# Graph attention on 4096 nodes: two x groups transposed at once, some ScalarE copies given to VectorE, row 0 in rising block order

## What was changed

TensorE transposes x groups 0 and 1 before it projects group 0, and group 2 before it projects group 1; group 1 uses another PSUM place. The transposes of the two weight matrices come after the projection of group 1, and VectorE copies them, not ScalarE, whose first work is now the signs. Their loads, and those of the combining weights and biases, are issued by SyncE behind the first x and adjacency loads, where ScalarE issued them at the start. For groups 1, 3 and 5 VectorE copies the low part of the transposed unit rows. Row 0 goes through its pairs of blocks from the lowest up, and the others from the highest down, as before. The first two units' similarities are issued between the last unit transposes; the first exponentials come ahead of the last copy of unit rows, and the fused weights' products and copies come later, in other PSUM banks. Without change are the arithmetic and the work per unit.

```diff
...
@@ -195,18 +195,18 @@
 
 
 
-        def pair_of(k):
-            return UNITS - 1 - k % UNITS
+        def pair_of(s, k):
+            return k if s == 0 else UNITS - 1 - k
...
@@ -241,15 +241,15 @@
 
             return [tile for tile, r in halves_packed(s, c, k) if r == 1]
 
-        VALUE_ORDER = [0] + list(range(NS - 1, 0, -1))
-
         def value_groups(k):
 
-            return [(at, g) for at, g in enumerate(VALUE_ORDER)
-                    if (g // 2 == pair_of(k) if g else k == 0)]
-
-        def values_split(k):
-            return sum(len(value_groups(i)) for i in range(k + 1))
+            return [2 * pair_of(0, k), 2 * pair_of(0, k) + 1]
...
@@ -288,23 +288,39 @@
                 sp.dma_start_transpose(words[:, tile // SUB, :, tile % SUB * P:(tile % SUB + 1) * P],
                                        row_words[:, tile % 2, :]).then_inc(words_in[tile % 2], 16)
 
+            def rows(w):
+                return w.rearrange("(k p) d -> p k d", p=P)
+
             stage_x(0, 0)
             stage_x(1, 1)
             load_adj(0, 0)
+            stage_x(2, 0)
             load_adj(0, 1)
-            for g in range(2, NS):
+            for dst, w in ((wself_in, w_self), (wnb_in, w_nb)):
+                sp.dma_start(dst, rows(w)).then_inc(w_in, 16)
+            stage_x(3, 1)
+            next_adj(0, 0)
+            sp.dma_start(wcomb_in, rows(w_comb)).then_inc(wc_in, 16)
+            for i, b in enumerate((b_self, b_nb)):
+                for k in range(KD):
+                    sp.dma_start(bcol[:, KD * i + k:KD * i + k + 1],
+                                 b[k * P:(k + 1) * P].rearrange("(p o) -> p o", o=1)).then_inc(wc_in, 16)
+            sp.dma_start(bcomb_in, b_comb.rearrange("(o d) -> o d", o=1).broadcast_to([P, D])).then_inc(wc_in, 16)
+            for g in range(4, NS):
                 stage_x(g, g % 2)
-                next_adj((g - 2) // 2, g % 2)
+                next_adj((g - 3) // 2, (g - 1) % 2)
                 if g % 2:
-                    move_words((g - 3) // 2)
-            for r in range(2):
-                next_adj(NS // 2 - 1, r)
+                    move_words((g - 5) // 2)
+            next_adj(SUB - 2, 1)
+            next_adj(SUB - 1, 0)
+            move_words(SUB - 2)
+            next_adj(SUB - 1, 1)
             move_words(SUB - 1)
 
             def load_mirror(s, c, k):
 
                 for kk in mirrored(s, k):
-                    b = 2 * pair_of(k) + kk
+                    b = 2 * pair_of(s, k) + kk
                     user = last_mirror(s, c, k)
                     if user:
                         sp.wait_ge(masked, unit_at(*user) + 1)
...
+                    b = 2 * pair_of(s, k) + kk
                     if b > s:
                         sp.wait_ge(lows, computed_before(s, c, k) + 1)
+                        if s == 1 and c == 0:
+                            sp.wait_ge(kept_done[b], 16 * NC)
                         sp.dma_start(kept[s, :, b, ds(c, 1), :, :, :].rearrange("t o p h n -> p t (o h n)"),
                                      exps_split[:, k % 2, kk, :, :, :].rearrange("p t h n -> p t (h n)")).then_inc(
                                          kept_done[b], 16)
@@ -437,11 +455,13 @@
 
             def transpose_x(g, odd):
 
-                since(pe, xt_copied, g)
+                if g != 1:
+                    since(pe, xt_copied, g)
                 pe.wait_ge(staged[odd], 8 * (g - odd) + 16)
+                base = 3072 if g == 1 else 0
                 for t in range(SUB):
                     for k in range(KD):
-                        at = (t * KD + k) * P
+                        at = base + (t * KD + k) * P
                         last = nc.tensor.transpose(ps_flat[:, at:at + P],
                                                    x_stage[odd][:, t, k * P:(k + 1) * P], ident32[:])
                 last.then_inc(xt_done, 1)
@@ -461,6 +481,7 @@
 
                 pe.wait_ge(unit_done, g + 1)
                 since(pe, ut_copied, g)
+                since(pe, ul_copied, g // 2)
                 dst = ps_flat[:, 3072:4096].bitcast(f16)
                 for h in range(2):
...
@@ -471,66 +492,81 @@
                 last.then_inc(ut_done, 1)
 
             transpose_x(0, 0)
+            transpose_x(1, 1)
             project(0, 0)
+            transpose_x(2, 0)
+            project(1, 1)
             pe.wait_ge(w_in, 16 * 2)
             transpose_weights(6, wself_in)
             transpose_weights(7, wnb_in)
-            transpose_x(1, 1)
-
             pe.wait_ge(w_tc, 3)
-
-            def two_groups(i):
-                for odd in range(2):
-                    g = 2 * i + 1 + odd
-                    transpose_x(g + 1, odd)
-                    project(g, 1 - odd)
-                    transpose_unit(g - 1)
-
-            for i in range(NS // 2 - 1):
-                two_groups(i)
+            transpose_unit(0)
+
+            for g in range(2, NS - 1):
+                transpose_x(g + 1, (g + 1) % 2)
+                project(g, g % 2)
+                transpose_unit(g - 1)
             project(NS - 1, 1)
-            transpose_unit(NS - 2)
-
-            pe.wait_ge(max_laid, 1)
-            pe.wait_ge(wh_copied, NS)
-            nc.tensor.matmul(ps[:, 5, 0:P], ones32[:], diag_max[:], start=True, stop=True).then_inc(max_spread, 1)
-
-            def fuse_weights(i, wT):
-
-                for kd in range(KD):
+
+            def spread_max():
+
+                pe.wait_ge(max_laid, 1)
+                pe.wait_ge(wh_copied, NS)
+                nc.tensor.matmul(ps[:, 5, 0:P], ones32[:], diag_max[:], start=True, stop=True).then_inc(max_spread, 1)
+
+            def fuse_weights(i, wT, kds=range(KD)):
+
+                for kd in kds:
                     for km in range(KD):
-                        last = nc.tensor.matmul(ps[:, 2 + i, kd * D:(kd + 1) * D], wT[:, km, kd * P:(kd + 1) * P],
+                        last = nc.tensor.matmul(ps[:, 4 + 2 * i, kd * D:(kd + 1) * D], wT[:, km, kd * P:(kd + 1) * P],
                                                 wcomb_in[:, KD * i + km, :], start=(km == 0), stop=(km == KD - 1))
-                last.then_inc(fused, 1)
+                if kd == KD - 1:
+                    last.then_inc(fused, 1)
 
             def sum_bias():
 
                 pe.wait_ge(bc_done, 1)
+                pe.wait_ge(all_max, 1)
                 for k in range(2 * KD):
-                    last = nc.tensor.matmul(ps[:, 4, 0:D], bcast[:, k, :], wcomb_in[:, k, :],
+                    last = nc.tensor.matmul(ps[:, 5, D:2 * D], bcast[:, k, :], wcomb_in[:, k, :],
                                             start=(k == 0), stop=(k == 2 * KD - 1))
                 last.then_inc(bias_summed, 1)
 
-            pe.wait_ge(wc_in, 16 * 6)
-            fuse_weights(0, wselfT)
-            transpose_unit(NS - 1)
-            fuse_weights(1, wnbT)
-
...
+            def similarities(s, c, k, some=None):
...
+                for kk in some or kks:
...
-                last.then_inc(sims, 1)
+                if some is None or kks[-1] in some:
+                    last.then_inc(sims, 1)
+
+            pe.wait_ge(xt_copied, NS)
+            pe.wait_ge(ut_copied, 2)
+            pe.wait_ge(ul_copied, 1)
+            similarities(0, 0, 0, [0])
+            transpose_unit(NS - 2)
+            spread_max()
+            similarities(0, 0, 0, [1])
+            pe.wait_ge(wc_in, 16 * 6)
+            fuse_weights(0, wselfT, [0])
+            transpose_unit(NS - 1)
+            pe.wait_ge(ut_copied, 4)
+            pe.wait_ge(ul_copied, NS // 2 - 1)
+            similarities(0, 0, 1)
+            fuse_weights(0, wselfT, [1])
+            pe.wait_ge(ut_copied, NS)
+            fuse_weights(1, wnbT)
+            sum_bias()
 
...
@@ -539,8 +575,8 @@
...
-                    pe.wait_ge(vl_done, values_split(k))
-                rows = [values[:, NC * (2 * pair_of(k) + kk) + c, :] for kk in range(2)]
+                    pe.wait_ge(vl_done, 2 * (k + 1))
...
@@ -572,18 +608,13 @@
 
             def attention_tile(s):
 
-                if s == 0:
-                    pe.wait_ge(ut_copied, NS)
                 for c in range(NC):
                     for q in range(UNITS):
-                        if s == 0 and c == 0 and q == 1:
+                        if s > 0 or c > 0 or q > 1:
+                            similarities(s, c, q)
+                        if s == 0 and c == 0 and q == LEAD:
 
                             pe.wait_ge(fused_copied, 2)
-                        similarities(s, c, q)
-                        if s == 0 and c == 0 and q == 1:
-                            sum_bias()
-                        if s == 0 and c == 0 and q == LEAD:
-
                             pe.wait_ge(bias_done, 1)
                         attend_behind(s, c, q)
 
@@ -689,23 +720,7 @@
 
         @block.scalar
         def _(act):
-            def rows(w):
-                return w.rearrange("(k p) d -> p k d", p=P)
```

(149 more changed lines are left out.)

2 lines of the change are left out of this document (1 added, 1 removed).

## What the kernel has to compute

```python
# x (4096, 256) f32, adj (4096, 4096) int32, W (256, 256)
Wh = x @ W.T
norms = norm(Wh, axis=1)
sim = Wh @ Wh.T / (norms * norms.T + 1e-8)
alpha = softmax(where((adj > 0) | eye, sim, -inf), axis=1)
x = layernorm(x + alpha @ Wh)

mask = adj > 0
agg = mask @ x / max(sum(mask, axis=1), 1)
combined = concat([x @ W_self + b_self, agg @ W_nb + b_nb])
x = layernorm(x + relu(combined @ W_comb + b_comb))
```

## Baseline

| what | value |
|---|---|
| time, median of 3 runs | 881.73 us (880.97 to 882.5) |
| the profiled execution: time, span | 886.36 us, 884.6 us |
| TensorE busy | 849.1 us (96%) |
| VectorE busy | 617.6 us (70%) |
| ScalarE busy | 350.7 us (40%) |
| GpSimd busy | 30.2 us (3%) |
| granted TensorE clock, mean | 0.992 of full |

### One profiled run, no edit

One profiled execution on the slowest core, in us unless ns is written; L12 is line 12 of the kernel. 1 busy time (PEld: TensorE's weight loads), 2 busy tenths in 40 slices (PEclk: granted clock), 3 DMA queues, 4 the chain that ended last, 5 costly groups with the idle time before them and its releaser, 6 DMA issues.

```text
span 884.6 us, 14952 instructions
## 1 busy us (share of the span) xinstructions
PE 849.1 (96%) x5830; PEld 580.3 (66%) x5830; DVE 617.6 (70%) x1680; ACT 350.7 (40%) x429; POOL 30.2 (3%) x44
## 2 busy tenths in 40 slices
PE   6788999999999999999999989999999999999996
PEld 5664666666667667777777858877455455555585
DVE  2778867786697678778788778798465465465474
ACT  3999767655665546556454533121100000000000
POOL 1110000000000000000000000000000000000000
PEclk9998999999999999999999999999999999999998
DMA  7862999876688798999999999992111011011000
GB/s 270 253 217 83 278 342 286 239 213 205 194 220 232 193 248 188 275 226 237 284 253 247 260 244 202 174 166 34 39 34 45 27 25 47 25 25 48 24 26 24
DMA packets 229030, 147.14 MB, mean 166 GB/s; under 512 B 149728, under 2 KB 220768, under 8 KB 220768
## 3 DMA queue, kind: packets, MB, share of 16 engines
q1 hardware_dynamic: 226896, 144.74, 64.3%
q10 hardware_dynamic: 2064, 1.44, 0.5%
HBM read 76.94 MB, written 33.55 MB: 125 GB/s over the span
## 4 chain that ended last, share of the span: by engine, by line
issue 89%; DVE 4%; ACT 2%; PE 2%; DMA 1%; POOL 1%; SPq 0%; POOLq 0%; DVEq 0%
DVE values L966 1%; DVE mask L890 1%; ACT edges L732 1%; ACT similar L722 1%; PE ps L456 1%; DMA exps_split<-in_x_dram 1%; PE ps L445 1%; DVE exps_split L997 1%; DMA Ph<-in_L_gnn_W_dram 1%; DVE mask L885 1%; ACT square_junk L714 0%; PE ps L469 0%; PE ps L502 0%; DVE Pl L1021 0%; DVE Ph L1021 0%
## 5 line engine op out<-in xcount | busy, mean ns | idle before, releaser
L553 PE MATMUL ps<-values,Ph 128*128 128x257 f16 x1024 | 279.9, 273 | 6.4 <-DVE Pl L1021 3.4
L555 PE MATMUL ps<-values,Ph 128*128 128x256 f16 x1024 | 280.9, 274 | 0.0
L557 PE MATMUL ps<-values,Pl 128*128 128x257 f16 x1024 | 279.2, 273 | 0.0
L529 PE MATMUL ps<-similar 128*128 128x512 f16 x864 | 200.8, 381 | 3.1 <-DVE exps_split L997 2.9
L605 PE MATMUL ps<-mask,values 128*128 128x512 f16 x896 | 195.7, 379 | 0.4 <-DVE mask L919 0.4
L919 DVE TENSOR_SCALAR mask<-words 128x512 uint16<-128x512 uint16 (+1 forms) x544 | 127.9, 280 | 46.7 <-PE ps L605 46.2
L605 PEld LDWEIGHTS ps<-mask,values 128*128 128x128 f16 x896 | 87.6, 98 | 103.6 <-DVE mask L919 0.9
L770 ACT ACTIVATE ps<-ps,exp_bias 128x1024 f32<-128x1024 f32 (+1 forms) x80 | 80.1, 1001 | 170.4 <-PE ps L529 170.3
L529 PEld LDWEIGHTS ps<-similar 128*128 128x128 f16 x864 | 84.3, 98 | 90.7 <-DVE exps_split L997 4.0
L997 DVE TENSOR_TENSOR exps_split<-ps,exps_split 128x1024 f16<-128x1024 f32 (+1 forms) x80 | 89.3, 1116 | 77.8 <-ACT exps_split L779 77.4
L732 ACT ACTIVATE edges<-adj_in,minus_half 128x2048 uint8<-128x2048 int32 x64 | 128.8, 2013 | 29.9 <-DMA adj_in<-in_adj_dram 29.9
(11 more groups left out here) (111 smaller groups left out, 541.6 us busy)
## 6 DMA issues: line engine op xcount, KB each, us to landing
adj_in<-in_adj_dram SPq DMA_DIRECT2D x64, 1024.0 KB, 6.2
kept_exps<-exps_split SPq DMA_DIRECT2D x112, 256.0 KB, 3.8
X<-in_x_dram SPq DMA_DIRECT2D x4, 1024.0 KB, 9.1
out_dram<-similar SPq DMA_DIRECT2D x7, 512.0 KB, 2.9
exps_split<-in_x_dram SPq DMA_DIRECT2D x4, 512.0 KB, 5.0
mirror_in<-in_x_dram SPq DMA_DIRECT2D x4, 512.0 KB, 6.2
mirror_in<-kept_exps SPq DMA_TRANSPOSE x112, 4.4
similar<-values SPq DMA_TRANSPOSE x64, 2.4
```

The lines of the kernel that those rows point to most:

```text
L529: last = nc.tensor.matmul(sim_ps[k % 2][:, kk * SW:(kk + 1) * SW], similar[:, hj, d, ds(jb * P, P)], similar[:, hi, d, s * SW:(s + 1) * SW ...
L553: nc.tensor.matmul(out_ps[:, t, 0:D + 1], hi, row[:, 0:D + 1], start=first and kk == 0, stop=False, skip_group_check=True)
L555: nc.tensor.matmul(out_ps[:, t, 0:D], hi, row[:, LOW:LOW + D], start=False, stop=False, skip_group_check=True)
L557: last = nc.tensor.matmul(out_ps[:, t, 0:D + 1], lo, row[:, 0:D + 1], start=False, stop=end and kk == 1, skip_group_check=True)
```

## A guess before measuring

ScalarE was taken to bound the preparation, with TensorE nearly always busy behind it. Preparation 5 to 6 us and another 5 us after it made 10 us, less about half a us for later stalls: 872 us, range 866 to 878.

## Timing with the edit

The edit saved 0.9% of the run time.

The changed kernel takes 873.57 us (median of 6 runs, 873.31 to 877.61) against 882.12 us for the kernel before (6 runs, 880.97 to 886.16): ratio 0.991, 95% interval 0.9891 to 0.9928, 8.5 us less at the medians. The profiled execution of the changed kernel took 875.51 us and its span is 873.4 us, that of before is 884.6 us. The two profiled executions lie 4.2 us (before, 886.36) and 1.9 us (changed) above these medians, so their spans differ by more (11.2 us) than the medians do.

A forecast was written before the change was run, and what follows sets the result against it.

The forecast's parts named there:

- That the preparation is bound by ScalarE: Before the product with the values at 87.4 us: ScalarE busy all of 40 to 60 us; preparation would end 5 to 6 us sooner.
- the half copies: In the preparation: three half copies of unit rows leave ScalarE for VectorE, 2.9 us of work, counted as 2 to 3 us.
- The first step: At the kernel's start: the second projection, ending at 22.5 us before, should end some 3 us sooner.
- That the ramp gives another 5 us: After the preparation: early first similarities and exponentials, and low exponentials ahead of low values, were to save another 5 us.
- The lowered clock: Before the fourth unit's similarities: most of their 4.23 us at a granted clock of 0.83 was to be taken away.
- The wait of 2.9 us for low exponentials: Ahead of the fourth unit's similarities: this wait was to be taken away, within the 5 us behind the preparation.
- That less than half a us is lost later: Behind the earlier start of the products: later stalls were to give back about half a us.
- the path to the other side: Slower case, 884 us, chance 0.03: later loads hold up projections, VectorE becomes the limit, crowded row 0 traffic delays exponentials.

## Afterwards

### Why the time fell by 8.5 us, and which terms of the forecast were off

**Main cause.** Most of the gain comes from the ramp, that is the work between the last projection and the first product with the values, and the rest from the preparation ahead of it. In the kernel before, the product began 24.6 us behind the store of the last group of Wh (87.41 us against 62.81). In the changed kernel it is 17.4 us: the first similarities and exponentials, which need only the first groups in the rising order, run while the last unit rows are made, and low exponentials come ahead of low values. When the first similarities were put behind all unit transposes again, and the first exponentials behind the first values, the distance rose to 23.0 us and the kernel took 881.24 us, ratio to before 0.9983 (0.9965 to 1.0) instead of 0.991 (0.9891 to 0.9928). The difference of the ratios, 0.0073 of 882 us, is 6.4 us. The halves of the change alone give less sharp shares. With the changed ramp on the old preparation the distance was 17.5 us and the ratio 0.996 (0.9924 to 0.9996), or 3.6 us; with the new preparation and the old ramp the ratio was 0.9967 (0.9948 to 0.9985), or 2.7 us. They sum to 6.3 us at the medians, and their intervals leave room for the 8.5. Added to the new preparation, the ramp is thus worth 5.0 us (0.9967 to 0.991), row 0's loss told below included.

**That the preparation is bound by ScalarE, and what shortens it.** The forecast said that it would end 5 to 6 us sooner: 3 us from the start of the second projection and 2 to 3 us from the half copies. This is the term that was mis-sized. With the preparation alone the last group was stored 3.3 us sooner (59.48 us for 62.81), and in the profiled execution of the changed kernel 1.6 us.

- The first step was right in its place: the second projection ended 4.3 us sooner (18.2 us for 22.5), where 3 had been forecast. It was lost at once: the third group was stored at 32.16 us, against 31.02 before. VectorE copied the two weight matrices ahead of the first split of unit rows, and stood still for 2.59 us until these were transposed. TensorE waited 3.79 us for that split, and its granted clock was 0.50 (1.2 GHz) from 22 to 28 us. The next three groups of instructions took 8.25 us in sum at that clock, 5.73 us at the full one. With the weight copies behind the split, the third group was stored at 27.69 us and the last at 57.05, 5.8 us sooner than before. That matches the 5 to 6 us of the forecast in size only: 4.8 us of it came from the start, with a wait for x of 1.29 us that the forecast had not named, and 1.0 from the half copies. The forecast missed the new order in VectorE's queue.
- The half copies took 0.9 us each off ScalarE, as forecast, but gave back 1.5 us in place of 2 to 3. With whole copies ScalarE has no gap in 31 us and the groups follow at 6.07 us; with half copies they follow at 5.81 in the mean. The trace shows what takes over: unit transposes, x transposes, the copy of x and the split of unit rows go round between TensorE and VectorE in 6.03 us, so that the half copy in the middle of the preparation gives next to nothing (a step of 6.02 us), and the one behind the last x transposes its full 0.85 (5.22). That this loop is the cause is read from the trace and not shown by a run: with the split put ahead of the copy of x, VectorE waited 0.5 to 1.1 us for GpSimd instead, and the groups came no faster.

**That the ramp gives another 5 us.** The direction was right and the size short: up to the first product it was 7.2 us. The lowered clock is gone (0.83 before, 1.00 after, from 80 to 90 us), and 12 matmuls of similarities, 4.23 us long before, take 2.75. The wait of 2.9 us for low exponentials, though, is not taken away but moved: it no longer stands ahead of the first product, and two waits of the same kind, 2.3 us in sum, stand behind it. The rest came from filling VectorE and ScalarE sooner. The Trainium skill, Perfetto Trace Analysis, under "Optimization Strategy", says that where the most-contended engine changes over time, interleaving the regimes may help. The trace agrees: from 70 to 80 us VectorE is busy 9.84 us in the changed kernel, and 6.12 with the first similarities behind all unit transposes.

**That less than half a us is lost later.** This was too small. From the first product to the copy of row 0's sums it took 81.0 us before and 83.4 after. TensorE, which starts sooner, finds VectorE and ScalarE full (9.86 and 9.97 of 10 us at 80 to 90) and is idle for the 2.3 us just named. All kernels with the new order of row 0 show 83.0 to 83.6 us here, also the one with the first similarities behind all unit transposes; both kernels with the old order show 81.0 to 81.2. The rising order and the exponentials ahead of the values come together in these runs, so which of them costs this was not parted.

**The sum.** Of the forecast 10 us, the preparation was over by about 2 us and the loss in row 0 under by 2, the ramp short by 2. With the preparation as it came alone, the terms measured are 3.3 + 7.2 - 2.4 = 8.1 us; with the 1.6 us of the changed kernel's own trace they are 6.4, and the other 4.9 us between the two profiled executions lie behind row 0. That 873.57 us came so near to the forecast 872 is in part luck, as the errors have different signs. Of the path to the other side (late loads, VectorE as the limit, crowded traffic), VectorE was seen as the limit, in front of the third group and in the loop with TensorE. No wait of TensorE for a load stands in the changed kernel between its first instructions and 64 us.

**What stays open.** From the copy of row 0's sums to the end of the span, the profiled executions took 716.2 us (before) and 715.7 (old preparation with the new ramp), and 710.5 to 713.2 in those with the new preparation. The traces show where: between 170 and 640 us TensorE waited for VectorE and ScalarE 6.8 us in sum before, 7.8 with the old preparation and the new ramp, 5.1 with the new preparation alone and 3.5 in the changed kernel. In the kernel before, its granted clock was also 0.67 from 525 to 530 us, behind a wait of 2.5 us, and 1.00 there in the three others. The edits leave the work per unit there as it was, there is one profile of each kernel, and no run tested whether the new preparation is the reason or chance. So it is open too whether the two halves fall short of the 8.5 us for this reason. The move of the weight copies brought row 0's sums 4.2 us forward in its trace, and yet shows as 874.21 us (872.49 to 877.18), no better than the change by the clock.

### What to carry to other kernels

Where one stage is bound by one engine and the next by another, look first for work of the next stage that can start with the first parts of this one; here, with an order of blocks in which the first unit needs only the first groups, this overlap was worth about 6 us, and the unloaded and reordered preparation 2.7 by itself. When work is moved to an engine with spare time, look at what it stands in front of in that engine's queue, not only at the engine's busy share: 1.29 us of weight copies, and the 2.59 us that they waited for their input, cost a lead of 4 us. And when the busiest engine is relieved, read from the trace what runs just below it, since the gain ends there: ScalarE paced the groups at 6.07 us, a loop of two other engines takes 6.03, and 2.7 us of work was worth 1.5 us.

### What was unexpected of the hardware

In the changed kernel TensorE waited 3.79 us between the weight transposes and the first unit transposes, and its granted clock was 0.78 in the mean from 20 to 22 us, within that wait, and 0.50 from 22 to 28. The same instructions then took 1.86, 1.91 and 4.48 us instead of 1.07, 1.04 and 3.62. The other four kernels with the weight copies ahead of the split waited 3.79 us too, and each shows a granted clock near 0.50 from 24 to 26 us. With a wait of 2.26 us at the same place the clock stayed at 1.00. So 1.5 us more of waiting cost 2.5 us more behind it, and 1.7 to 2.6 in the other four. The Trainium skill, TensorE: Matmul & The Clock Gate, under "What's actually happening", tells of a clock that is lowered by default and released by activity; the trace agrees, with 0.50 (1.2 GHz) behind the idle time and 1.00 again from 28 us on.

VectorE copied 128x1024 f16 elements from PSUM in 0.69 us and as many f32 elements in 1.23 us, while ScalarE took 1.07 us for the f16 copy. The low halves were thus cheaper on VectorE than on the engine that they left.
